# Linear attention on one core: GpSimd's low parts over 128x256, and two output tiles moved behind the next block product

### Which function is being tuned?

```python
qkv = silu(x @ qkv_w.T)                     # split into q, k, v per head, d = 128
# per head, by blocks of 32 rows:
scores = (q @ k.T) * diag_decay
out    = scores @ v + (q * q_decay) @ kv    # kv: running state, decayed block by block
# over all heads:
xf   = attn * rsqrt(mean(attn * attn) + eps)
gate = sigmoid(x @ gate_w.T)
y    = (gate * norm_w * xf) @ out_w.T
x    = layernorm(x + y)
```

### What was edited?

GpSimd's `weights_low` subtracts block by block, seven instructions over 128x256 in the place of three over 128x512, 128x256 and 128x1024. In the first half of a head, output tile 2 is issued behind `p7`, tile 3 behind `p4`, and the transposes of the second batch's values ahead of `p7`. ScalarE's and VectorE's programs follow this order.

```diff
 # TensorE
                     if attend:
                         scores(a, 1, 2)
+                        turn_values(a, 1)
+                    p7(0, h)
                     if old:
                         out_tile(a - 1, 1, 2)
-                    p7(0, h)
-                    if attend:
-                        turn_values(a, 1)
+                    p4(0, h)
                     if old:
                         out_tile(a - 1, 1, 3)
-                    p4(0, h)
                     p3(0, h)
 # ScalarE
                         scores_high(a, 1, 2)
+                        values_high(a, 1)
                     if units:
                         copy(0, h, 2, kq[:, Q1, :])
-                    if attend:
-                        values_high(a, 1)
 # VectorE
                         scores_low(a, 1, 0)
                         scores_low(a, 1, 1)
+                        scores_scaled(a, 1, 2)
                     if old and units:
                         add_output(e, a - 1, 1, 1, O_B)
                     if attend:
+                        scores_low(a, 1, 2)
                         out_low(a, 0)
-                        scores_scaled(a, 1, 2)
                     if old and units:
                         add_output(e, a - 1, 1, 2, O_B)
-                    if attend:
-                        scores_low(a, 1, 2)
                     if units:
                         add(kq[:, Q1, :], Z_B, h * 6 + 3, "z_made", h * 4 + 1)
+                    if attend:
+                        values_low(a, 1)
+                    if units:
                         if old:
                             add_output(e, a - 1, 1, 3, O_B)
-                    if attend:
-                        values_low(a, 1)
 # GpSimd
                 def weights_low(g, h):
                     for piece, (blocks, src) in enumerate(W_PIECES):
                         e.wait_ge(cw_hi_done[g], h * 3 + piece + 1)
-                        e.tensor_tensor(cw_lo[g][:, blocks, :, :].rearrange("p w c n -> p (w c n)"), src(g),
-                                        cw_hi[g][:, blocks, :, :].rearrange("p w c n -> p (w c n)").bitcast(F32),
-                                        ALU.subtract).then_inc(cw_ready[g], 1)
+                        for i, w in enumerate(range(blocks.start, blocks.stop)):
+                            op = e.tensor_tensor(cw_lo[g][:, w, :, :].rearrange("p c n -> p (c n)"),
+                                                 src(g)[:, i * HALF_K * P:(i + 1) * HALF_K * P],
+                                                 cw_hi[g][:, w, :, :].rearrange("p c n -> p (c n)").bitcast(F32),
+                                                 ALU.subtract)
+                        op.then_inc(cw_ready[g], 1)
```

More of the change, by code:

```diff
@@ L1932, in body @@
                     if attend:
+                        scores_low(a, 1, 2)
                         out_low(a, 0)
-                        scores_scaled(a, 1, 2)
                     if old and units:
                         add_output(e, a - 1, 1, 2, O_B)
-                    if attend:
-                        scores_low(a, 1, 2)
                     if units:
                         add(kq[:, Q1, :], Z_B, h * 6 + 3, "z_made", h * 4 + 1)
-                        if old:
-                            add_output(e, a - 1, 1, 3, O_B)
                     if attend:
@@ L1945, in body @@
                     if units:
+                        if old:
+                            add_output(e, a - 1, 1, 3, O_B)
                         low(h, 1, q_l[:, 0, :], kq[:, Q0, :], q_h[:, 0, :])
```

### What did one profiled run look like?

How to read it: one execution, slowest core, us unless ns; L and a number is a source line. 1 busy time by engine, 2 the same in 40 slices (tenths; PEclk the granted TensorE clock), 3 DMA queues, 4 the chain that set the end, 5 groups by cost and what they waited for, 6 DMA issues and landing times.

```text
span 3026.7 us, 61541 instructions
## 1 busy us (share of the span) xinstructions
PE 2885.0 (95%) x21852; PEld 2504.5 (83%) x21852; DVE 2119.3 (70%) x4128; ACT 1373.4 (45%) x2543; POOL 1854.5 (61%) x1798
## 2 busy tenths in 40 slices
PE   7999999999799999999999899999999999999898
PEld 6888888888599998989997688888888888887786
DVE  4676666766667777767776677777777777777656
ACT  3444444544322222222221566666676666666322
POOL 7777777777777777777772555555555555553000
PEclk9999999999899999999999899999999999999899
DMA  3121111110133333322321111111111111110111
GB/s 97 39 45 24 23 44 38 44 17 10 42 97 91 87 84 87 86 81 80 89 74 40 42 49 42 48 45 45 42 49 42 49 45 45 43 47 18 53 52 36
DMA packets 173494, 159.61 MB, mean 53 GB/s; under 512 B 53168, under 2 KB 137264, under 8 KB 173328
## 3 DMA queue, kind: packets, MB, share of 16 engines
q1 hardware_dynamic: 117552, 91.06, 10.1%
q10 hardware_dynamic: 15552, 56.63, 5.4%
q0 software_dynamic: 40224, 9.60, 4.0%
HBM read 150.50 MB, written 6.68 MB: 52 GB/s over the span
## 4 chain that ended last, share of the span: by engine, by line
PE 86%; DVE 9%; issue 2%; ACT 2%; DMA 0%; DVEq 0%; SPq 0%; ACTq 0%
PE bank L401 22%; PE bank L403 21%; PE bank L402 21%; PE bank L970 18%; PE bank L562 2%; DVE rounded_c L1886 2%; DVE bf_code L1226 1%; DVE acc L1145 1%; PE bank L1518 1%; DVE plain_c L1895 1%; DVE plain_c L1827 1%; ACT plain_c L1708 1%; DVE stats L246 1%; PE bank L319 1%; DVE plain_code L1236 0%
## 5 line engine op out<-in xcount | busy, mean ns | idle before, releaser
L789 POOL DMA_INDIRECT gathered_rows<-in_codebook_dram,codes_at x1232 | 1221.1, 991 | 377.0 <-issue 375.2
L970 PEld LDWEIGHTS bank<-bf_code 128*128 128x128 bf16 x10560 | 594.0, 98 | 23.8 <-issue 20.0
L970 PE MATMUL bank<-bf_code 128*128 128x128 bf16 x10560 | 602.8, 220 | 10.5 <-DVE bf_code L1226 10.5
L401 PE MATMUL bank<-rounded_c 128*128 128x512 f32 (+3 forms) x1152 | 422.4, 367 | 41.3 <-DVE plain_c L1827 32.1
L2017 POOL TENSOR_TENSOR rounded_c<-plain_c,rounded_c 128x512 fp32r<-128x512 f32 (+2 forms) x192 | 293.0, 1539 | 236.1 <-ACT rounded_c L1666 236.1
L403 PE MATMUL bank<-rounded_c 128*128 128x512 f32 (+3 forms) x1152 | 417.1, 362 | 0.0
L402 PE MATMUL bank<-rounded_c 128*128 128x512 f32 (+3 forms) x1152 | 416.9, 362 | 0.0
L401 PEld LDWEIGHTS bank<-rounded_c 128*128 128x128 f32 x1152 | 218.0, 189 | 93.6 <-DVE plain_c L1827 36.4
L401 PE MATMUL bank<-rounded_a 128*128 128x512 f32 (+3 forms) x768 | 275.8, 359 | 10.8 <-DVE rounded_a L733 8.3
L1097 ACT ACTIVATE fp_code<-plain_code,row_shift 128x1024 f16<-128x1024 int32 x110 | 126.1, 1147 | 349.3 <-DVE bf_code L1226 280.9
L402 PE MATMUL bank<-rounded_a 128*128 128x512 f32 (+3 forms) x768 | 268.4, 349 | 0.0
(11 more groups left out here) (158 smaller groups left out, 5884.8 us busy)
## 6 DMA issues: line engine op xcount, KB each, us to landing
plain_code<-in_picked_rows_dram ACTq DMA_DIRECT2D x108, 512.0 KB
plain_c<-in_qkv_w_dram SPq DMA_DIRECT2D x96, 256.0 KB, 3.0
gathered_rows<-in_codebook_dram,codes_at POOLq DMA_INDIRECT x1232
plain_a<-in_w_q_dram SPq DMA_DIRECT2D x8, 1024.0 KB, 5.4
plain_a<-in_w_o_dram SPq DMA_DIRECT2D x8, 1024.0 KB, 5.5
plain_c<-in_gate_w_dram SPq DMA_DIRECT2D x32, 256.0 KB, 3.1
plain_c<-in_decay_dram SPq DMA_DIRECT2D x32, 256.0 KB, 2.6
plain_c<-in_out_w_dram SPq DMA_DIRECT2D x32, 256.0 KB, 2.5
```

The costliest lines, as they stand in the source:

```text
L401: e.matmul(out_ap, l_hi, r_hi, start=start, stop=False, skip_group_check=read_between)
L789: e.indirect_dma_start(gathered_rows[0:m, t % 2, k, c * CODE:(c + 1) * CODE], None, codebook, bass.IndirectOffsetOnAxis(ap=codes_at[0:m, t ...
L970: op = e.matmul(banks[G_BANK + q % PICK_RING][:, g * P:(g + 1) * P], row_hot[:, q // 2 % 2, b, at:at + P], part[:, b, :], start=(b == 0 an ...
```

### How long did it take before?

| | |
|---|---|
| median of 3 runs | 3020.83 us (3020.82 to 3025.27) |
| profiled execution, its own time | 3028.52 us |
| its span | 3026.7 us |
| TensorE matmul / VectorE / ScalarE / GpSimd busy over the span | 95% / 70% / 45% / 61% |
| 1900 to 2100 us, in linear attention | TensorE 194.61, VectorE 146.34, ScalarE 137.59, GpSimd 110.89 us busy, granted clock 1.00 |
| the same two low parts of scores (L1886) in a first batch, at 2017.07 us | 1.22 us |
| start of the matmul behind the wait at tile 2, in two heads | 2001.63 and 2036.40 us |
| the slot free before the second of these | 2035.17 us |

### What did the forecast say?

The prediction took TensorE to bound the linear-attention stage at 34.77 us a head; closing a 1.34 us hole and reopening 0.35 us in 30 heads saves 30 us, giving 2991 us, range 2981 to 3007.

### What happened to the run time?

New time over old: 0.9902, so faster.

The kernel went from a median of 3020.82 us to 2992.15 us (2987.46 to 2997.73, four runs): the ratio is 0.9902 with a 95% interval of 0.9883 to 0.9922, 28.7 us by the medians. The profiled execution of after took 2993.34 us with a span of 2991.5 us.

A forecast was written before the change was run, and what follows sets the result against it.

The forecast's parts named there:

- TensorE sets the pace: Linear-attention stage, 34.77 us a head: TensorE at full clock bounds it, losing about 1.34 us at second-batch output tile 2.
- VectorE is late: Before the add of tile 1: two score low parts take 3.07 us beside GpSimd, against 1.22 us where GpSimd is idle.
- covers the hole: At output tile 2, first half: transposes and six third-product matmuls, about 0.44 + 1.37 us, fill the 1.34 us wait.
- The split lets VectorE in earlier: GpSimd's low parts in smaller instructions: VectorE gets in earlier; no size given.
- the sum: Linear-attention stage, 30 of 32 heads: 30 x (1.34 - 0.35) = 30 us saved.
- GpSimd's longer work costs nothing: Seven low parts take 5.17 us against 4.62, twice a head 1.1 us more; GpSimd idles over 40%, nothing charged.
- A hole of 0.28 to 0.6 us comes back: Ahead of the first half's fourth block product, now one tile behind the third: 0.28 to about 0.6 us, taken as 0.35.

### Why the time was right and the reason was not

The main cause of the gain is that GpSimd's low parts of the weights no longer hold up VectorE's two score low parts for so long ahead of output tile 2; moving the output tiles is not what gave it. With the split alone, in the old order, the kernel took 2991.47 us, as much as the whole change (2992.15 us). With the move alone it took 3030.81 us, slower than before by 0.26%. And with neither, only that one GpSimd instruction issued behind two others, it took 2985.14 us: VectorE's two low parts ahead of the waiting output tile fell from 3.07 to 1.59 us, and TensorE's wait of 1.07 us was gone.

Point by point:

- *TensorE sets the pace and loses about 1.34 us a head at output tile 2, since VectorE's add of tile 1 is late.* Right: with the change that wait is gone, and 30 heads took 27.25 us less, from ScalarE's table load of head 1 to that of head 31.
- *VectorE is late because its low parts run beside GpSimd's wide low part and the sum of squares.* Right, and shown by the run that only issued the wide one later: 1.59 us for the low parts in place of 3.07.
- *The move, which puts the transposes and six matmuls ahead of tile 2, covers the hole.* This is the step that failed. With the move alone the wait at tile 2 was gone, but the first half kept holes of 0.6 us in its place (0.25 ahead of the fourth product, 0.35 ahead of second-batch output tile 3), and a wait of 1.06 us, as long as the old one, appeared in the second half at first-batch output tile 3. GpSimd makes such low parts twice a head, in the first half those of the second pair (v and gate), in the second half those of the next head's first pair (k and q). In the new order VectorE waits 0.92 us for TensorE's tile 1, so its next low parts start as GpSimd's other wide instruction does (2018.80 and 2018.92 us) and take 3.36 us. Before, they had begun 1.04 us ahead of it and took 1.22. The prediction looked at the half that the move touches and took for granted when the engines meet in the other. Which of the moved pieces puts TensorE behind VectorE there was not tried.
- *The split lets VectorE in earlier.* Named, but given no share in the sum; it carried the gain. In the old order it cut the low parts from 3.07 to 2.26 us and the wait from 1.07 to 0.26 us. In the new order it cut the second-half low parts from 3.36 to 1.70 us, and splitting only the first pair's low parts, made there, brought the move from 3030.81 to 2997.46 us.
- *GpSimd's longer work costs nothing.* Right for TensorE: GpSimd's busy time rose from 110.89 to 130.68 us in 200, and nothing of TensorE waits for it from 1700 to 2700 us.
- *A hole of 0.28 to 0.6 us comes back ahead of the fourth product.* Right in size: 0.27 us with the whole change, where the sum took 0.35. The sum was 30 x 0.99 = 30 us, and 27.25 us were measured, 0.91 us a head. By the holes alone it should be more, about 1.34 - 0.27 = 1.07 us; the 0.16 us a head between shows in no single gap of TensorE over 0.1 us above the usual, and its cause stays open.

So the number came out right because the hole was sized from the trace and was closed, though mostly by the other part of the change. That is luck: the same sum, with the split at nothing, would have stood for the move alone, which took 3030.81 us. What the move adds to the split is not settled. With the split alone a hole of about 0.54 us is left at tile 2, and with both 0.27 us ahead of the fourth product stands in its place; the 30 heads took 1015.91 us with both and 1018.86 us with the split alone, 3 us that the medians (2992.15 and 2991.47 us) do not show.

How the engines hold each other up is seen in the kernel before, ahead of the late add of tile 1 (timeline, VectorE and then GpSimd, each of the two score low parts on its own):

```profile
2032.68 1.52 DVE L1886 TENSOR_TENSOR rounded_c<-plain_c,rounded_c 128x512 fp32r<-128x512 f32 x1
2034.11 1.64 DVE L1886 TENSOR_TENSOR rounded_c<-plain_c,rounded_c 128x384 fp32r<-128x384 f32 x1
...
2031.23 2.40 POOL L2017 TENSOR_TENSOR rounded_c<-plain_c,rounded_c 128x1024 fp32r<-128x1024 f32 x1 [1.92 <-ACT rounded_c L1666]
2033.60 1.74 POOL L2030 TENSOR_TENSOR plain_c<-plain_c 128x512 f32<-128x512 f32 x1
```

The first low part ends 0.57 us after GpSimd's wide instruction (2033.63 us), the second 0.41 us after its sum of squares (2035.34 us); in the first batch at 2017.07 us the two took 0.75 and 0.55 us. So the wide instruction holds up the first, and the sum of squares, which it pushes behind itself, the second. With the wide one issued later (the run of 2985.14 us) the sum of squares started 0.73 us ahead of the low parts, and the second was back at 0.55 us. It matters where the inputs lie: beside GpSimd's instruction at 2018.11 to 2020.55 us, VectorE's add with one input in PSUM took 0.69 us, and the 128x384 low part right after it, with both inputs in SBUF, 1.16 us. The Trainium skill has this on its page "SBUF — State Buffer", under "SBUF: two separate sides": of a VectorE instruction with two SBUF inputs and a GpSimd instruction that reads SBUF, whichever starts first holds the port pair that they share for the whole instruction, and the other is blocked. The traces here agree, in both directions: with the move alone GpSimd's 128x1024 took 2.83 us instead of 2.42 where VectorE's low part had started 0.12 us before it.

### What carries over to other kernels?

When a VectorE instruction with two SBUF inputs is on the path to TensorE, look for the GpSimd instruction that runs beside it; shortening that one, or issuing it a little later, can give what reordering TensorE does not (2991.47 and 2985.14 us here, against 3030.81 us for the reordering alone). After moving work on one engine, check the phase of all the other wide instructions in the loop: a wait that is covered in one half can come back in the other at the same length. Where a change has two parts that aim at one wait, give each its own share in the forecast and time each alone.

### What did the hardware show?

GpSimd's subtraction cut into 128x256 pieces takes longer by itself, and longer again beside VectorE: in the kernel before one over 128x256 took 739 ns where 128x1024 took 2423 ns, so four would be 2.96 us; beside VectorE's low parts the four took 3.29 us (split alone, at 2010.00 us) and 3.89 us (move with the first pair split, at 2032.77 us). The pieces and VectorE's instructions delay each other, so the wait does not vanish with the split but shrinks: the pair of low parts took 1.22 us with GpSimd idle beside most of it, 2.26 us beside pieces, and 3.07 us beside the wide instruction and the sum of squares behind it.
